# Order of small operations moved on four engines of a gated attention block

## The diff under test

Operations change their place in the lists; none is added or taken away.

1. GpSimd, step 2 (`a == 0`): `y_low` stands behind the wait for `xr` instead of ahead of it, as in later steps.
2. VectorE, steps 2 to 7: `sums_low(i, 1)` stands behind both halves of `inverse(i, 1)` instead of between them.
3. Ahead of step 1 on VectorE: `hidden_low(0, 1)` behind `keys_low(1)` and `weigh_values(1)`. ScalarE: `ek_high(1)` ahead of `hidden_high(0, 1)`.
4. Step 1: TensorE turns the embedding behind the denominators instead of inside the numerators; on ScalarE `emb_high` and on VectorE `emb_low` stand ahead of `sums_high` and `sums_low`.
5. VectorE, step 2: `head_stats(e)` ahead of `turn_key_squares(d)`.

```diff
 # GpSimd, step
-                if a == 0:
-                    y_low(pool, i)
                 pool.wait_ge(xr_done, DC * (a + 1))
-                if a > 0:
-                    y_low(pool, i)
+                y_low(pool, i)
                 xk_low(pool, a)
                 xr_low(pool, a)
...
 # VectorE, inverse
-            def inverse(n, c, between=None):
+            def inverse(n, c):
...
                 dve.scalar_tensor_tensor(out=bank(0, c), in0=bank(1, c), scalar=-2.0, in1=tile(y, c, T),
                                          op0=ALU.mult, op1=ALU.mult).then_inc(den_read, 1)
-                if between is not None:
-                    between()
                 dve.wait_ge(den_read, DC * n + c + 1)
...
 # VectorE, ahead of step 1
             hidden_low(0, 0)
             keep_values(1, 3)
-            hidden_low(0, 1)
             keys_low(1)
             weigh_values(1)
+            hidden_low(0, 1)
...
 # VectorE, step 1
                 recip(i, 0)
+                emb_low(d)
                 sums_low(i, 1)
-                emb_low(d)
                 recip(i, 1)
...
 # VectorE, step
-                inverse(i, 1, lambda: sums_low(i, 1))
+                inverse(i, 1)
+                sums_low(i, 1)
                 gate_inverse(i)
                 make_y(i)
                 if a == 0:
                     key_max(d)
+                    head_stats(e)
                 mix_k(a)
                 mix_r(a)
...
                 turn_key_squares(d)
-                if a == 0:
-                    head_stats(e)
                 attention_sum(i, p)
...
 # ScalarE, ahead of step 1
             hidden_high(0, 0)
+            ek_high(1)
             hidden_high(0, 1)
-            ek_high(1)
...
 # ScalarE, step 1
                 act.wait_ge(v_done, d)
+                emb_high(d)
                 sums_high(i, 1)
-                emb_high(d)
...
 # TensorE, step
                 weigh(i, 0, 1, ek_hi, ek_lo, ek_lo_done, den_done)
-                if i > 1:
+                if i == 1:
+                    turn_emb(d, 1 - p)
+                else:
                     add_hidden(b, 0)
...
-                def ahead_of_low():
-                    add_hidden(b, 1, rest=False)
-                    if i == 1:
-                        turn_emb(d, 1 - p)
-
-                weigh(i, 1, 2, ev_hi, ev_lo, ev_lo_done, num_done, lambda: add_hidden(b, 1, high=False), ahead_of_low)
+                weigh(i, 1, 2, ev_hi, ev_lo, ev_lo_done, num_done, lambda: add_hidden(b, 1, high=False),
+                      lambda: add_hidden(b, 1, rest=False))
```

## The computation

```python
def _aft_local(emb, ...):
    q = emb @ wq + bq; k = emb @ wk + bk; v = emb @ wv + bv
    w = pos_bias * mask                      # |t - j| < 64
    ek = exp(k - max_k); ew = exp(w - max_w)
    num = einsum('tj,bjd->btd', ew, ek * v)
    den = einsum('tj,bjd->btd', ew, ek)
    y = sigmoid(q) * num / den
    return y @ wo + bo
# one block
emb = layernorm(x) + ctx
a = layer_norm(_aft_local(emb) + emb, gamma, beta)
xattn = layer_norm(relu(a @ w1 + b1) @ w2 + b2 + a, gamma, beta)
x = x + tanh(g_xattn) * xattn
n = layernorm(x); prev = n shifted by one row
xr = mu_r * n + (1 - mu_r) * prev; xk = mu_k * n + (1 - mu_k) * prev
out = sigmoid(xr @ W_r.T) * (square(relu(xk @ W_k.T)) @ W_v.T)
x = x + tanh(g_ffn) * out
```

## Baseline

| what | value |
|---|---|
| time, median of 3 runs | 452.53 us (452.06 to 452.7) |
| the profiled execution's own time, and its span | 452.7 us, 451.0 us |
| TensorE matmul busy | 433.1 us, 96% |
| VectorE busy | 378.7 us, 84% |
| ScalarE busy | 287.0 us, 64% |
| GpSimd busy | 291.0 us, 65% |
| matmul busy in 60 to 75 us | 15.00 of 15 us |
| matmul busy in 125 to 135 us (step 2) | 6.62 of 10 us |
| matmul busy in 165 to 217 us (step 3) | 51.40 of 52 us |
| granted TensorE clock | 1.00 |

### Its profile

One profiled execution on the slowest core, in us unless ns is written; L12 is line 12 of the kernel. 1 busy time (PEld: TensorE's weight loads), 2 busy tenths in 40 slices (PEclk: granted clock), 3 DMA queues, 4 the chain that ended last, 5 costly groups with the idle time before them and its releaser, 6 DMA issues.

```text
span 451.0 us, 8151 instructions
## 1 busy us (share of the span) xinstructions
PE 433.1 (96%) x2892; PEld 393.2 (87%) x2892; DVE 378.7 (84%) x769; ACT 287.0 (64%) x453; POOL 291.0 (65%) x230
## 2 busy tenths in 40 slices
PE   8999999999969999999999999999999999999985
PEld 8889788889859888898989888998989998998975
DVE  5898878989778979799797979799788877678877
ACT  2682663848485578745967477745876387629373
POOL 2866857564768557894878647894677453773632
PEclk9999999999999999999999999999999999999999
DMA  8840320452224750447315650436213330011002
GB/s 274 288 140 2 118 92 4 140 144 57 93 92 145 198 140 1 140 134 207 93 51 168 190 146 21 141 102 191 96 47 110 90 122 19 1 48 47 3 0 94
DMA packets 43498, 47.23 MB, mean 105 GB/s; under 512 B 8513, under 2 KB 39745, under 8 KB 43457
## 3 DMA queue, kind: packets, MB, share of 16 engines
q1 hardware_dynamic: 42368, 45.13, 32.8%
q10 hardware_dynamic: 1088, 1.57, 1.0%
HBM read 30.76 MB, written 15.93 MB: 104 GB/s over the span
## 4 chain that ended last, share of the span: by engine, by line
POOL 26%; issue 21%; PE 18%; DVE 9%; ACT 2%; DMA 1%; SPq 0%; POOLq 0%; ACTq 0%; DVEq 0%
PE ps L1851 18%; POOL ek_lo L242 4%; POOL ev_lo L242 4%; POOL x_beta L650 3%; DVE hid_lo L1144 3%; POOL emb L354 2%; POOL xk_lo L242 2%; POOL a_rows L650 1%; POOL rs_fin L630 1%; POOL rs_ff L630 1%; POOL nmr_fin L633 1%; DVE xk L1067 1%; POOL rs_mid L630 1%; POOL ve_ff L621 1%; DVE xk L919 1%
## 5 line engine op out<-in xcount | busy, mean ns | idle before, releaser
L1851 PE MATMUL ps<-w_hi,hid_hi 128*128 128x256 f32 x248 | 61.1, 282 | 0.9 <-ACT hid_hi L1805 0.9
L1851 PE MATMUL ps<-w_lo,hid_hi 128*128 128x256 f32 x248 | 60.8, 282 | 0.0
L1626 ACT ACTIVATE hid_hi<-ps,b 128x512 fp32r<-128x512 f32 x60 | 37.7, 681 | 23.1 <-PE ps L1851 23.0
L1851 PE MATMUL ps<-a_hi,w_hi 128*128 128x512 f32 x128 | 50.8, 397 | 0.0
L1851 PE MATMUL ps<-a_hi,w_lo 128*128 128x512 f32 x128 | 50.7, 396 | 0.0
L242 POOL TENSOR_TENSOR ek_lo<-y,ek_hi 128x1024 fp32r<-128x1024 f32 x13 | 36.2, 2781 | 21.3 <-DVE xr L1067 17.5
L1851 PEld LDWEIGHTS ps<-w_hi,hid_hi 128*128 128x128 f32 x248 | 46.7, 188 | 1.8 <-issue 1.4
L1851 PEld LDWEIGHTS ps<-w_lo,hid_hi 128*128 128x128 f32 x248 | 46.6, 188 | 0.3
L1144 DVE SCALAR_TENSOR_TENSOR hid_lo<-ps,neg_b,hid 128x512 fp32r<-128x512 f32 x60 | 41.3, 737 | 3.4 <-ACT hid L1632 3.3
L1632 ACT ACTIVATE hid<-hid_hi,neg_b 128x512 f32<-128x512 f32 x60 | 40.0, 722 | 0.0
L1851 PE MATMUL ps<-w_hi,hid_lo 128*128 128x256 f32 x248 | 36.1, 285 | 1.2 <-DVE hid_lo L1144 0.4
(11 more groups left out here) (287 smaller groups left out, 1412.4 us busy)
## 6 DMA issues: line engine op xcount, KB each, us to landing
x_in<-in_x SPq DMA_DIRECT2D x8, 512.0 KB, 5.1
emb<-in_ctx SPq DMA_DIRECT2D x8, 512.0 KB, 4.3
x_beta<-in_x SPq DMA_DIRECT2D x8, 512.0 KB, 4.4
out<-out_sb SPq DMA_DIRECT2D x7, 512.0 KB, 4.5
key_room<-norm SPq DMA_DIRECT2D x6, 512.0 KB, 2.6
y<-key_room SPq DMA_DIRECT2D x24, 128.0 KB, 2.9
fin_room<-xk SPq DMA_DIRECT2D x6, 512.0 KB, 2.6
out_sb<-fin_room SPq DMA_DIRECT2D x24, 128.0 KB, 2.9
```

Source lines behind the costliest of these rows:

```text
L1626: act.activation(tile(hi, b, T), bank(relu_pair(n, q), b), ACT.Relu, bias=b1[:, m:m + 1]).then_inc(hid_hi_done, 1)
L1851: return pe.matmul(o, s, m, start=start, stop=stop, skip_group_check=True)
```

## Timing with the edit

Slower: a run takes 0.86% more time than it did.

The changed kernel took 456.18 us (median of 4, 455.56 to 456.66) against 452.6 us for the kernel before in the same runs: ratio 1.0086, 95% interval 1.0068 to 1.0103, so 3.6 us slower. The profiled execution took 455.75 us with a span of 454.0 us, 3.0 us more than the span before.

A forecast was written before the change was run, and what follows sets the result against it. The prediction took TensorE, busy 96% of the span, to bound the kernel. Its terms 1.3 + 0.8 + 1.7 = 3.8 us took 452.5 to 456.3 us, range 453.2 to 458.8.

The forecast's parts named there:

- sum of 3.8 us: Whole kernel: 1.3 ahead of and in step 1, 0.8 in step 2 and 1.7 in steps 3 to 7.
- the late sums: Steps 3 to 7: `sums_low` behind the second inverse stops TensorE about 0.35 us in each of five steps, +1.7 us.
- the two moves in step 2: Step 2: later `y_low` delays `xk_lo` but is mostly absorbed, moved `head_stats` helps a little; +0.8 us together.
- Ahead of and in step 1: Ahead of and in step 1: TensorE waits for `emb` and `hid_lo`, and an earlier `emb_low` closes a gap; net +1.3 us.
- about 0.6 us for `hid_lo`: Ahead of the first loop step: transposes at 62.88 wait for `hid_lo` of quarter 1, near 63.5, 0.6 us more.
- about 1 us for `emb`: Just after the denominators, near 65: TensorE waits about 1 us for `emb`, which ends near 66.7.
- win 0.4 us later: Later in the same step: the earlier `emb_low` closes a TensorE gap of 0.4 us behind `hid_lo`.
- `y_low` would be mostly absorbed: Step 2: TensorE waits for `xk_lo`, but was idle 3.4 us just behind that place, and GpSimd has later gaps.
- into an idle stretch of VectorE: Step 2: `head_stats` moved into idle VectorE time helps a little, counted within the +0.8 us.
- the 7 us of products ahead of `make_y`: Middle steps: the chain of waits runs through about 7 us of TensorE products, where the stop of about 0.35 us falls.

## Afterwards

### Why the total was right, and which steps of it were wrong

The prediction was 456.3 us and the measurement 456.18 us, slower as forecast. That the sum of 3.8 us was right is in good part luck, as two errors of opposite sign nearly cancelled: the late sums were put at 1.7 us and cost 0.76 alone, and the two moves in step 2 were put at 0.8 us, while 1.6 us of the 3.6 are left for them and for what the parts do to each other.

**The main cause.** Three parts of the change carry the 3.6 us, and no single one carries most of it.

1. The order ahead of and in step 1 costs 1.2 us: with these edits alone the kernel took 453.61 us against 452.38, and leaving only them out of the change took 1.6 us off.
2. `sums_low` behind the second half of the inverse costs 0.8 us alone (453.14 against 452.38).
3. `head_stats` ahead of the mixes in step 2 costs nothing alone (452.35 against 452.38), but 1.5 us in the company of the others: the changed kernel with only this put back took 454.52 us, ratio 1.0043 (1.0028 to 1.0058) against 1.0086 (1.0068 to 1.0103). It makes `xr` late, and the chain that ended last runs from there over the low halves of `y`, `xk` and `xr` on GpSimd.

Moving `y_low` behind the wait for `xr`, the most visible wait in the changed trace (TensorE stops 3.87 us for it), is worth 0.2 us alone; the changed kernel without this move took 455.94 us against 456.18.

**Ahead of and in step 1, +1.3 us forecast: right in mechanism and size.** The prediction said that TensorE would stop about 0.6 us for `hid_lo` and about 1 us for `emb`, and win 0.4 us later (these terms give 1.2, which it wrote as 1.3). The trace has 0.71 and 0.88 us, the 0.4 us stop is gone, and step 2 starts 1.01 us later; alone the part measures +1.23 us.

**Step 2, +0.8 us forecast, +1.33 us in the trace: mis-sized, and one step was wrong.** The prediction was right that `y_low` would be mostly absorbed. It said that `head_stats` had moved "into an idle stretch of VectorE" and "helps a little". In fact it had moved ahead of the two mixes, where 1.1 us of idle time faced 1.8 us of work. So `xr`, and through it `y_low` and `xk_low` on GpSimd, came later. Counted from the guess that opens step 2, the mixes of `xr` start at 15.39 us in the kernel before, at 15.95 us with `head_stats` alone moved, at 15.31 us with everything but `head_stats` moved, and at 16.67 us with the whole change. The late sums bring VectorE's work ahead of the mixes later (the maximum of the keys starts at 12.00 us into the step instead of 11.29), so `head_stats` no longer finds the idle time that it filled alone. That the late sums are the only partner is not shown: with the sums put back the kernel still took 454.68 us against 452.44.

The prediction put the edits of step 2 into one figure and did not follow what they do to each other, and it counted the late sums from step 3 on only, though they move in step 2 too, where alone they made the step 0.38 us longer (58.56 us against 58.18). It also took no account of the clock, which fell to 0.72 on average from 128 to 134 us. That made TensorE's products slower, but in the trace of the changed kernel it was not what set the time: compared with the kernel that has only `head_stats` put back, whose clock stayed at 1.00 there, TensorE resumed 1.35 us later in the step and the whole step was 1.32 us longer, while the 1.3 us that the products lost fell into a wait of ScalarE for GpSimd.

**Steps 3 to 7, +0.35 us each and 1.7 us in all forecast: wrong.** The stop was there as predicted (TensorE loses 0.36 us in step 3), and it does lie inside the 7 us of products ahead of `make_y`. The step that failed is the next one, that whatever is lost there lengthens the step by as much. Steps 3 to 5 kept their length, 154.28 us together against 154.31, because the first mix of `xk` on VectorE, which stands behind `make_y`, took 1.23 us in the kernel before and 0.74 us when it started later; beside the longer one GpSimd was still at work on `emb`, which is the likely reason and was not tested alone. Of these steps only step 6 paid (50.36 us against 49.90), where TensorE had been busy without a gap, and the stretch from the guess of step 7 to the end (0.23 us). With this edit alone the kernel took 0.76 us more, not 1.7, a part of it in step 2.

**What stays open.** Whether the lower clock costs nothing in the other executions too was not measured, nor why it fell in one and not in the next; in the kernel with only the sums and `head_stats` moved it did hold up ScalarE in the trace. A lower mean clock did not go with a longer time in the kernel before: of 25 executions on one chip 18 had a mean clock of 0.994 to 0.997 and a median of 452.2 us, and 7 had 0.999 or 1.000 and a median of 452.7 us. How much of the excess each pair of edits makes is within the noise of these runs; only the 1.5 us of `head_stats` in the whole is clear of it.

### What to carry to other kernels

A chain of waits names one route, and a stop on it is paid only if nothing behind it takes it up: before a small stop is multiplied by the number of steps, follow it to the next operations and ask whether one of them waits for something else or runs longer than its like elsewhere (here a mix of 1.23 us among mixes of 0.74). Several small moves in one stage share one slack, so that each can look free alone and the last one pays (here -0.03 us alone, 1.5 us in company); test them by leaving one out of the whole as well as by adding one. An idle stretch is usable only up to the moment when the next operation's inputs are ready.

### What the runs showed that was not expected

TensorE's clock did not simply follow the length of the stop. Behind a stop of 3.31 us (`y_low` moved alone) it stayed at 1.00, and behind one of 2.92 us (`sums_low` and `head_stats` moved) it fell to 0.50, the level of 1.2 GHz of the two levels 1.2 and 2.4 GHz, for some six microseconds, in which a product of 512 columns took 0.63 us instead of 0.39. In the second kernel TensorE had also stopped 1.54 us for the sums 12 us earlier, in the first 0.81 us, but so it had with the sums alone moved, where the clock stayed at 1.00 behind a stop of 2.01 us. Each of these is one execution: with `y_low` alone moved the mean clock was 1.000 in the traced one and between 0.991 and 1.000 over its ten executions, so a trace tells where the clock fell in that execution, and not that the kernel does so each time. The Trainium skill, page "TensorE: Matmul & The Clock Gate", section "What's actually happening", says that the array runs at 1.2 GHz once TensorE has been idle and at 2.4 GHz when it is busy; the two levels agree with the 0.50 and 1.00 of these traces. The fall also came with the edits ahead of step 1 alone (0.89 from 121 to 136 us, stop of 2.30 us), and there step 2 was no longer for it, 58.13 us against 58.18.
